# Perceiver block on one core: the first batch's nine tiles of left keys in three groups of three

## The edit

The nine left tiles are made in three groups of three, on TensorE behind the fourth chunk of the second, the third and the fourth block's keys; the wait for the weights' low part moves ahead of the first group. A left tile takes the ring's bank that the unit of keys three places before it leaves, and the first three chunks of blocks three and four wait until the left tile in their bank is copied out. ScalarE makes the first three high parts behind the scores of block 0 and the rest, with the odd copies, at the end of each block. VectorE makes the first three low parts and the first group's work behind the maxima of block 0, the second group's behind those of block 1, the third group's behind those of block 2.

```diff
         def left_bank(j):
-            return ring[(KEYS + j) % RING]
+            return ring[(keys_then(j) + j) % RING]
+
+        def keys_then(j):
+
+            return KC * (j // RING + 2)
...
                     score(b, i - 1, 1)
+                    if not past and i == 1:
+                        for j in range(LEFT_SLOTS):
+                            left_high(j)
                     key(b, i, 2)
...
-                    if not past and i == 2:
-                        for j in range(LEFT_SLOTS):
-                            left_high(j)
-                if not past:
-                    for j in range(LT):
-                        if j % 2:
-                            left_value(j)
-                        if j + LEFT_SLOTS < LT:
-                            left_high(j + LEFT_SLOTS)
+                    if not past:
+                        for j in range(RING * (i - 1), RING * i):
+                            if j % 2:
+                                left_value(j)
+                            if j + LEFT_SLOTS < LT:
+                                left_high(j + LEFT_SLOTS)
...
+            def left_group(n):
+                for j in range(RING * n, RING * (n + 1)):
+                    if j % 2 == 0:
+                        left_value(j)
+                    if j + LEFT_SLOTS < LT:
+                        left_low(j + LEFT_SLOTS)
+
...
                 largest(b, 0, 1)
+                if not past:
+                    for j in range(LEFT_SLOTS):
+                        left_low(j)
+                    left_group(0)
                 for i in (1, 2):
...
                     elif i == 1:
-                        for j in range(LEFT_SLOTS):
-                            left_low(j)
+                        left_group(1)
                 if not past:
-                    for j in range(LT):
-                        if j % 2 == 0:
-                            left_value(j)
-                        if j + LEFT_SLOTS < LT:
-                            left_low(j + LEFT_SLOTS)
+                    left_group(2)
...
                     pe.wait_ge(y_lo_ok, KC * b + c + 1)
+                if isinstance(b, int) and b == 0 and i >= 2 and c < RING:
+                    left_emptied(RING * (i - 2) + c)
                 emptied(b, unit)
...
                 pe.wait_ge(left_lo, j + 1)
-                if j < RING:
-                    pe.wait_ge(act_out, KEYS + 1 - RING + j)
-                else:
-                    left_emptied(j - RING)
+                pe.wait_ge(act_out, keys_then(j) + 1 - RING + j % RING)
...
+            def left_group(n):
+                for j in range(RING * n, RING * (n + 1)):
+                    left_values(j)
...
                 keys(b, 1, 3)
+                if not past:
+                    pe.wait_ge(wv_lo, 1)
+                    left_group(0)
                 for i in (2, 3):
...
                     keys(b, i, 3)
+                    if not past:
+                        left_group(i - 1)
                 if not past:
-                    pe.wait_ge(wv_lo, 1)
-                    for j in range(LT):
-                        left_values(j)
                     left_emptied(LT - 2)
                 values(b, 0)
```

## The computation

```python
# x (16, 64, 512), ctx_1024 (16, 1601, 512); 16 heads of 32
q = _split_heads(_layernorm(x) @ Wq)
k = _split_heads(y @ Wk)
v = _split_heads(y @ Wv)
attn = jnp.einsum('bhid,bhjd->bhij', q, k) * SCALE
attn = jax.nn.softmax(attn, axis=-1)
out = jnp.einsum('bhij,bhjd->bhid', attn, v)
return out.transpose(0, 2, 1, 3).reshape(b, n, h * d) @ Wp + bp
```

## The kernel as it stood

| | |
|---|---|
| median of 3 runs | 1852.61 us (1852.07 to 1852.99) |
| the profiled execution's own time | 1856.79 us |
| its span in the trace | 1855.0 us |
| PE busy | 1819.4 us, 98% of the span |
| DVE / ACT / POOL busy | 62% / 45% / 49% |
| granted TensorE clock, mean | 0.995 |
| load of the packed left keys (`v_sb<-y_left`) | 2304 KB, 10.3 us from issue to landing |
| nine tiles of left values on PE (`ring<-wv_s,left_parts`) | 108 matmuls from 93.35 us, 24.74 us |

### One profiled run, no edit

The page is one execution under the profiler, slowest core; times in us unless marked ns, Lnnn a source line. Parts: engine busy times, 40 slices in busy tenths (PEclk is TensorE's granted clock), DMA queues, the critical chain, the costliest instruction groups (busy, mean ns, idle before and its releaser), DMA issues. The chain is left out here.

```text
span 1855.0 us, 65510 instructions
## 1 busy us (share of the span) xinstructions
PE 1819.4 (98%) x28940; PEld 1586.9 (86%) x28940; DVE 1142.1 (62%) x1366; ACT 842.3 (45%) x1046; POOL 907.5 (49%) x830
## 2 busy tenths in 40 slices
PE   7999999999999999999999999999999998999998
PEld 6878898989898989898989898988888876777887
DVE  5554848484748475757566565757484757574265
ACT  4534545454545454544444454545453523344332
POOL 0234737383838382828373646455564644435111
PEclk9999999999999999999999999999999998999999
DMA  6310202020202020202020201111020222033110
GB/s 225 132 53 2 82 3 82 3 81 3 81 4 81 3 82 3 81 4 81 3 81 4 81 15 70 42 42 64 21 82 2 74 95 72 25 92 102 46 57 24
DMA packets 43373, 101.18 MB, mean 55 GB/s; under 512 B 19136, under 2 KB 20672, under 8 KB 42976
## 3 DMA queue, kind: packets, MB, share of 16 engines
q1 hardware_dynamic: 43104, 96.88, 14.9%
HBM read 86.48 MB, written 8.29 MB: 51 GB/s over the span
## 5 line engine op out<-in xcount | busy, mean ns | idle before, releaser
L540 POOL TENSOR_TENSOR fold<-fold,prob 128x256 f32<-128x256 f32 (+1 forms) x704 | 725.0, 1030 | 55.2
L111 PE MATMUL ring<-y_parts,w_keep 128*128 128x402 f32 (+1 forms) x3072 | 610.0, 352 | 1.4 <-PEq L187 1.4
L111 PEld LDWEIGHTS ring<-y_parts,w_keep 128*128 128x128 f32 x3072 | 554.6, 189 | 15.3 <-issue 1.8
L111 PE MATMUL ring<-wv_s,y_parts 128*128 128x512 f32 x2304 | 552.1, 396 | 0.0
L111 PEld LDWEIGHTS ring<-wv_s,y_parts 128*128 128x128 f32 x2304 | 427.7, 188 | 95.4
L534 POOL TENSOR_TENSOR fold<-prob 128x256 f32<-128x256 f32 x64 | 69.1, 1079 | 655.0 <-ACT prob L592 655.0
L557 ACT ACTIVATE k_sb<-ring 128x402 f32<-128x402 f32 (+1 forms) x256 | 129.4, 506 | 364.9 <-PE ring L111 364.9
L735 DVE TENSOR_TENSOR prob<-prob,peak_rows 128x1024 f32<-128x1024 f32 (+1 forms) x192 | 277.7, 1499 | 11.8 <-ACT peak_rows L588 11.8
L582 ACT ACTIVATE prob<-s_ps 128x1536 f32<-128x1536 f32 (+1 forms) x128 | 200.0, 1562 | 133.9 <-PE s_ps L883 133.9
L592 ACT ACTIVATE prob<-prob 128x1024 f32<-128x1024 f32 (+1 forms) x192 | 207.4, 1123 | 2.9 <-DVE prob L735 2.9
L883 PEld LDWEIGHTS s_ps<-q_sb,k_sb 32*64 32x64 f32 x13312 | 156.0, 130 | 29.9 <-issue 29.9
(11 more groups left out here) (208 smaller groups left out, 1576.1 us busy)
## 6 DMA issues: line engine op xcount, KB each, us to landing
y_raw<-yT SPq DMA_DIRECT2D x48, 804.0 KB, 7.3
y_raw<-yT SPq DMA_DIRECT2D x16, 792.0 KB, 9.9
f_raw<-w_ffn SPq DMA_DIRECT2D x22, 512.0 KB, 3.5
v_sb<-y_left SPq DMA_DIRECT2D x1, 2304.0 KB, 10.3
v_sb<-v_left SPq DMA_DIRECT2D x16, 130.0 KB
p_x<-x SPq DMA_DIRECT2D x4, 512.0 KB, 6.5
q_scratch<-p_x SPq DMA_DIRECT2D x8, 256.0 KB, 2.0
q_sb<-q_scratch SPq DMA_DIRECT2D x16, 128.0 KB, 9.2
```

Source lines behind the costliest of these rows:

```text
L111: mm = pe.matmul(out, left(a, c), right(b, c), start=(c == 0 and n == 0), stop=(c == DC - 1 and n == 2))
L540: pool.tensor_tensor(acc[0:m], acc[0:m], prob[0:m, i, t, :], ALU.add).then_inc(sum_step, 1)
```

## Timing with the edit

New time over old: 0.9986, so close to no change.

| | before | after |
|---|---|---|
| median over 22 runs each | 1854.82 us (1851.38 to 1857.05) | 1851.63 us (1850.42 to 1854.08) |
| ratio after / before | | 0.9986, 95% interval 0.9979 to 0.9992 |
| span of the profiled execution | 1855.0 us | 1851.6 us |

The changed kernel is faster by 0.14%, 2.6 us, which is within the 0.2% to which the prediction gave a chance of 0.67. Over these 22 runs the kernel before also sits higher than in its first three (1854.82 against 1852.61), so the ratio is the number to read; the forecast 1849.6 against 1852.61 is 0.9984, inside the interval.

A forecast was written before the change was run, and what follows sets the result against it. The prediction took TensorE, busy 98% of the span, as the bound. Removing 1.3 us of wait and 1.7 us of clock loss saves 3.0 us, giving 1849.6 us, range 1848.0 to 1852.6.

The forecast's parts named there:

- the 0.2% to which the prediction gave a chance of 0.67: Whole kernel: time changes by at most 0.2%, chance 0.67; faster by more 0.25, slower 0.08.
- the forecast 1849.6: Whole kernel: predicted time after the change in us, 0.16% below before.
- The tiles themselves save nothing: Nine tiles of left keys on TensorE: same matmuls before and after, so moving them saves nothing by itself.
- 1.3 us for the wait: TensorE's transpose for block 1's peaks at 85.58 us: its 1.30 us wait for VectorE's reduction goes.
- 1.7 us for the clock: Windows from 80 to 100 us, clock 0.88 and 0.95: 1.2 + 0.5 us lost, expected to go with the wait.
- the group of three tiles: TensorE between block 2's keys and block 1's peak transpose: by then VectorE's reduction has nothing ahead; no separate size.
- The risk that did not come: First group of left tiles: possible new wait on VectorE's first subtraction, with 0.6 us of slack predicted.
- The way to slower: First group and value phase: late ScalarE and VectorE, holes over 1 us each with clock dips, about 1857 us; slower 0.08.

## Review

### Why the prediction was right

**The main cause.** The kernel is faster because VectorE's first three subtractions for the left keys no longer stand ahead of its reduction of block 1's peaks. They made TensorE wait 1.30 us at 85.58 us, and behind that wait the granted clock fell to 1.2 GHz. With those three subtractions (and the three copies of ScalarE that feed them) moved behind block 0's maxima and scores, and TensorE's nine tiles left in one go as before, the kernel took 0.9986 of before (0.9977 to 0.9996), the same as the whole change with 0.9986 (0.9979 to 0.9992). With a wait of 1.41 us put back into the changed kernel at the same step, the gain was gone: 1.0001 (0.9992 to 1.0010). ScalarE has a share in the delay: in the kernel before VectorE stood idle for 1.94 us ahead of the three subtractions, until ScalarE had made the first of its copies, begun at 81.41. The runs moved the copies and the subtractions together and don't divide the delay between them.

**The tiles themselves save nothing.** The prediction said that the nine tiles are the same work wherever they stand. They took 24.6 us in one go and 24.6 us in three groups. That held.

**The sum.** It was 1.3 us for the wait and 1.7 us for the clock, 3.0 in all. From block 1's last eviction (ScalarE's copy of the products out of PSUM) to the first tile of values the change took 2.99 us away (51.83 to 48.84), and nothing of it was given back: behind that point both kernels take 1737.1 us. The ratio's 2.6 us (1.5 to 3.9) agrees. The two terms are slightly off in opposite directions. Between the turn of the maxima (the transposes on TensorE that feed the reduction) and the spreading of peaks (the ones that wait for it) 5.26 us became 3.79 with only the first three parts moved, 1.47 us for a wait listed as 1.30; and the 6.19 us of work behind it had taken 7.77, so the clock's part was 1.58 us and not 1.7, the latter read off windows of ten microseconds.

**The clock belongs to the hole.** The prediction took the loss of clock as a consequence of the wait because it stood behind it. A trace with both in it can't show that. The changed kernel with 1.41 us of wait put back does: its clock went to 0.50, and the same matmuls took 7.77 us again instead of 6.19. A wait of 3.02 us at the same step gave 7.68, a wait of 0.54 us gave 6.23 with the clock at 1.00. So at this step the loss came whole or not at all. The Trainium skill, "TensorE: Matmul & The Clock Gate", section "What's actually happening", says that the clock has a full and a half state, that the slow one is the default and that activity lifts it. The traces agree on the two levels: behind the waits of 1.30, 1.41 and 3.02 us there are windows at 0.50, with 1.00 before the waits and again after. That the slow one is the default, no run here shows.

**A wait of that length is not enough by itself.** The prediction needed the fall only at its one wait, but the same trace has a longer one without a fall. At 41.84 us TensorE had waited 1.44 us, and the clock stayed at 1.00 for over 15 us behind it; the other six traces show the same wait and the same clock. Here from the kernel before, the wait and the window of all engines around it (busy time of PE, PEld, DVE, ACT and POOL, then PEclk, DMA share, GB/s; PEld is TensorE's loading of weights, PEq its sequencer):

```profile
41.84 11.24 PE L111 MATMUL ring<-y_parts,w_keep 128*128 128x402 f32 x60 [1.44 <-PEq L187]
...
40.00:50.00 10.00, 8.56 (x47) 8.18 (x46) 0.00 (x0) 2.12 (x4) 0.00 (x0) 1.00 0.81 264
```

What tells this wait from the one at 85.58 us was not tested. The price of 3.0 us is that of the one step.

**What the prediction gave too much credit.** It said that the group of three tiles put between block 2's keys and the turn of block 1's maxima gives VectorE room, and that the reduction then has nothing ahead of it. The trace of the changed kernel shows the room (reduction at 96.62, needed at 100.01), but the version without groups has it too: reduction at 80.45, needed at 83.82. And the group brings VectorE work of its own ahead of the reduction, the last of it a subtraction from 95.35 to 96.14, done 0.48 us before the reduction could start. The grouping, which is most of the diff, is neutral in time; only the move of the first three parts pays.

**The risk that did not come.** The prediction gave the first group 0.6 us between the end of VectorE's first subtraction and the moment when TensorE comes free. It took the start of an eviction on ScalarE (66.10) for that moment; in the changed kernel TensorE goes on 0.20 us ahead of that start (65.42 against 65.62). The three subtractions ran from 64.56 in 1.89 us together, so the first ended near 65.2, and TensorE started the first left tile at 65.42 with no wait: the margin was about 0.2 us. The way to slower, that ScalarE and VectorE miss their catching-up time ahead of the values, would have needed a wait in the value phase. None is listed there: VectorE's last copy of a left tile ran at 114.66, the tile of values that needs its bank at 118.52.

**The level.** The forecast 1849.6 us hung on 1852.61 us for the kernel before, a median of three; over 22 runs that kernel has 1854.82, and the changed one 1851.63. The level of the kernel before moved by 2.2 us between the two sets, nearly as much as the gain, so that 1851.63 lies inside the range of 1848.0 to 1852.6 says less than the ratio: 0.9984 forecast, 0.9986 measured.

### What to carry to other kernels

Where one engine is nearly always busy, list its waits, and for each look at the granted clock behind it: here a wait listed as 1.30 us cost 3.0 us, while one of 1.44 us in the same trace left the clock at 1.00. Then look at what the late engine did just before, and move only that: moving the three copies and three subtractions gave what a rebuilt order of tiles gave. Putting the reduction ahead of the subtractions instead, a smaller edit still, was not tried. A gain of this size is better read between two marks in the traces than from whole times: over the seven traces the start of block 1's last eviction, up to which TensorE's work is the same, alone varied by 2.4 us (63.71 to 66.10).

### What the runs showed of the hardware

- At the spreading of block 1's peaks a wait of TensorE listed as 0.54 us cost the delay alone (49.62 us from block 1's last eviction to the first tile of values, against 48.84 without it, clock 1.00). Waits of 1.30 and 1.41 us there cost 1.6 us more through the clock, and one of 3.02 us cost 1.5 us more, not twice as much. Each length was traced once, and where between 0.54 and 1.30 the change lies was not tried.
- Other waits of such a length left the clock at 1.00 in all seven traces: the one of 1.44 us ahead of the first keys, and one of 1.17 to 1.89 us near 1540 us, in the work behind the cross-attention. Why was not tested.
- The first batch has a second wait with a fall of the clock behind it, which the change doesn't touch. In the kernel before TensorE stops for 1.64 us between the 48th and the next matmul of one run of scores, with no semaphore named, and the clock behind it reads 0.55 and 0.60:

```profile
56.62 0.78 PE L883 MATMUL s_ps<-q_sb,k_sb 32*64 32x64 f32 x48
59.04 0.90 PE L883 MATMUL s_ps<-q_sb,k_sb 32*64 32x64 f32 x64 [1.64 <-issue]
...
56.00:58.00 2.00, 1.40 (x52) 1.00 1.05 423
58.00:60.00 2.00, 0.96 (x65) 1.00 1.01 414
60.00:62.00 2.00, 2.00 (x7) 0.55 0.45 177
62.00:64.00 2.00, 2.00 (x8) 0.60 0.00 0
```

  In all seven traces it stands there, 1.64 to 1.94 us long, while the DMA engines are busy (414 to 423 GB/s here). That the transfers hold up TensorE's instructions is a guess; no run here tested it.
